# Attention operands loaded in two parts, two result buffers, and a rule for which product TensorE takes first

## The diff under test

The operands of a unit are loaded in two parts: the first 512 columns, which group 0 of the unit needs, and the other 1536, on which a semaphore of their own tells. Maximum products wait for the first part before group 0 and for the second before group 1. The loads of units 0 and 1 are now placed by the plan where they were fixed, except unit 0's, which comes first in both parts. The result y has two buffers in turn, each with its own semaphore, so that a result waits for the store of the one before the last. The plan's rule for TensorE changes: where both could start, a score product goes before a maximum product if the share of maximum products already given exceeds that of the score products by more than 0.06, otherwise a maximum product goes first. SyncE, ScalarE, VectorE and TensorE now wait at the start of a layer until GpSimd has cleared the old semaphores.

```diff
@@ -540,6 +540,7 @@
 SLOT_RING = 4
 WEIGHT_RING = 3
 TIE = 0.05
+LEAD = 0.06
 
 FIRST = {"turn_out": -1, "turn_q": -1, "peaks": 0, "scores": 1, "value": 2}
 LATE = {"out": 3, "down": 3, "turn_hidden": 4, "up": 4, "route": 4, "turn_x": 4}
@@ -547,6 +548,8 @@
 
 def attention_lanes(S, put, turns):
     m = q = 0
+    for part in range(2):
+        put("sp", "pair", ("pair", (1, part)), 2.5 if turns == 1 else 6.0, [], ("pair", 1, part), lands=12.0)
     for u in range(S.HG * S.B):
         if turns > 1:
             put("sp", "values", ("values", (u,)), 0.5, [("values", u - 1)] if u else [], ("staged", u), lands=8.0)
@@ -574,10 +577,13 @@
                 q += 1
             put("dve", "sums", ("sums_out", (u, g)), 0.69, [("value", q - 1)], ("sums", u, g))
             put("pe", "turn_out", ("turn_out", (u, g)), 0.45, [("sums", u, g)], ("turn_out", u, g), frees=("y", u, g))
-            put("dve", "sums", ("turn_out", (u, g)), 0.75, [("turn_out", u, g)], ("y", u, g))
-            put("sp", "store_y", ("store_y", (u, g)), 0.5, [("y", u, g)], None)
+            n = S.GB * u + g
+            put("dve", "sums", ("turn_out", (u, g)), 0.75, [("turn_out", u, g)] + ([("y stored", n - 2)] if n > 1 else []), ("y", u, g))
+            put("sp", "store_y", ("store_y", (u, g)), 0.5, [("y", u, g)], ("y stored", n), lands=12.0)
             if g == S.GB - 1 and u + 2 < S.HG * S.B:
-                put("sp", "pair", ("pair", (u + 2,)), 2.5 if turns == 1 else 6.0, [("scores", m - 1)], ("pair", u + 2), lands=8.0)
+                for part in range(2):
+                    put("sp", "pair", ("pair", (u + 2, part)), 2.5 if turns == 1 else 6.0, [("scores", m - 1)] if part == 0 else [],
+                        ("pair", u + 2, part), lands=6.0 + 6.0 * part)
             if g == S.GB - 1 and turns == 1 and u + 2 < S.HG * S.B:
                 put("sp", "values", ("values", (u + 2,)), 0.5, [("value", q - 1)], ("values", u + 2), lands=8.0)
 
@@ -591,9 +597,8 @@
                     w = TOK if c < g else (t + 1) * P
                     for j in range(4):
                         after = [("peak", k - MAX_BANKS)] if k >= MAX_BANKS else []
-                        opens = u > 1 and g == t == c == j == 0
-                        if opens:
-                            after.append(("pair", u))
+                        if u and g < 2 and t == c == j == 0:
+                            after.append(("pair", u, g))
                         put("pe", "peaks", ("peaks", (u, g, t, j, c, k)), w / 2400, after, ("peaks", k))
                         put("dve", "peak", ("peak", (u, g, t, j, c, k)), w / 960 + 0.155 + 0.05 * (c == g), [("peaks", k)], ("peak", k))
                         k += 1
@@ -779,7 +784,8 @@
                 return None
             able = [h for h in heads if h[0] <= min(heads)[0] + TIE]
             if engine == "pe":
-                return min(able, key=lambda h: FIRST.get(h[2], LATE.get(h[2], 5)))
+                ahead = share("peaks") - share("scores") > LEAD
+                return min(able, key=lambda h: {"peaks": ahead, "scores": not ahead}.get(h[2], FIRST.get(h[2], LATE.get(h[2], 5))))
             return min(able, key=lambda h: (h[2] == "peak", h[1]))
 
         while True:
@@ -955,7 +961,7 @@
         nm = sb("nm", [P, GT * 4])
         sumsT = sb("sumsT", [P, TOK])
         inv = sb("inv", [P, GT * 4])
-        y = sb("y", [P, GT, 4, HD])
+        y = [sb(f"y{n}", [P, GT, 4, HD]) for n in range(2)]
         acc = sb("acc", [P, GT, C])
         pick = sb("pick", [P, S.TILES, E])
         if stack:
@@ -1011,7 +1017,8 @@
         peak_full, peak_taken = sem("peak_full"), sem("peak_taken")
         shift_ready, causal_done, reach_set, ones_set = sem("shift_ready"), sem("causal_done"), sem("reach_set"), sem("ones_set")
         work_full, work_dve = sem("work_full"), sem("work_dve")
-        y_stored = sem("y_stored")
+        y_stored = [sem(f"y_stored{n}") for n in range(2)]
+        rest_in = [sem(f"rest_in{n}") for n in range(2)]
         chain, tick, setup = sem("chain"), sem("tick"), sem("setup")
         ff_stored = sem("ff_stored")
         work_act = sem("work_act")
@@ -1055,29 +1062,29 @@
 
         @block.sync
         def _(sp):
-            def load_pair(u):
+            sp.wait_ge(keep["cleared"], layer + 1)
+            apart(sp, tick)
+            def load_pair(u, part):
 
                 hg, b = divmod(u, S.B)
-                rows = slice(b * T, (b + 1) * T)
-                arrived = pair_in[u % 2]
+                cols = slice(TOK, T) if part else slice(0, TOK)
+                rows = slice(b * T + cols.start, b * T + cols.stop)
+                arrived = (rest_in if part else pair_in)[u % 2]
                 if stack:
-                    sp.dma_start(QT[u % 2][:, 0, :], d["qT0"][hg, :, rows]).then_inc(arrived, 16)
-                    if u == 0:
-                        sp.wait_ge(setup, 1)
-                        apart(sp, tick)
-                    elif u == 1:
-                        sp.wait_ge(ones_set, 2)
+                    sp.dma_start(QT[u % 2][:, 0, cols], d["qT0"][hg, :, rows]).then_inc(arrived, 16)
+                    if u < 2 and part == 0:
+                        sp.wait_ge(ones_set if u else setup, u + 1)
                         apart(sp, tick)
                     for j in range(4):
                         slot = slice(SLOT * j, SLOT * (j + 1))
-                        sp.dma_start(KZ[u % 2][slot, j, :], d["kT0"][hg, slot, rows]).then_inc(arrived, 16)
+                        sp.dma_start(KZ[u % 2][slot, j, cols], d["kT0"][hg, slot, rows]).then_inc(arrived, 16)
                 else:
                     heads = slice(hg % 2 * 4 * HD, (hg % 2 + 1) * 4 * HD)
                     for n, (q_part, k_part) in enumerate(PRODUCTS):
                         slot = slice(HD * n, HD * (n + 1))
-                        sp.dma_start(QT[u % 2][slot, :, :], d["qp"][q_part, hg // 2, heads, rows]
+                        sp.dma_start(QT[u % 2][slot, :, cols], d["qp"][q_part, hg // 2, heads, rows]
                                      .rearrange("(j e) t -> e j t", j=4)).then_inc(arrived, 16)
-                        sp.dma_start(KZ[u % 2][slot, :, :], d["kp"][k_part, hg // 2, heads, rows]
+                        sp.dma_start(KZ[u % 2][slot, :, cols], d["kp"][k_part, hg // 2, heads, rows]
                                      .rearrange("(j e) t -> e j t", j=4)).then_inc(arrived, 16)
 
             def load_values(u):
@@ -1102,18 +1109,19 @@
                 sp.dma_start(XT[c % 2][:], d[f"xnT{layer}"].rearrange("k p t -> p k t")[:, :, c * TOK:(c + 1) * TOK])\
                     .then_inc(group_in[c % 2], 16)
 
-            load_pair(0)
+            load_pair(0, 0)
             if stack:
-                for g in range(S.GB):
+                load_rows(0, 0)
+                load_pair(0, 1)
+                for g in range(1, S.GB):
                     load_rows(0, g)
                 load_values(0)
+                load_values(1)
+                load_shared1(sp, a, keep)
             else:
                 load_group(0)
+                load_pair(0, 1)
                 load_group(1)
-            load_pair(1)
-            if stack:
-                load_values(1)
-                load_shared1(sp, a, keep)
             for kind, args in plan.sp:
                 if kind == "store_y":
                     u, g = args
@@ -1121,12 +1129,13 @@
                     wait_freed(sp, ("y", u, g))
                     apart(sp, tick)
                     sp.dma_start(d[f"y{layer}"][hg, :, b * S.TB + g * GT:b * S.TB + (g + 1) * GT, :],
-                                 y[:].rearrange("p t h e -> p t (h e)")).then_inc(y_stored, 16)
+                                 y[(S.GB * u + g) % 2][:].rearrange("p t h e -> p t (h e)")).then_inc(y_stored[(S.GB * u + g) % 2], 16)
                 elif kind == "pair":
-                    u, = args
-                    sp.wait_ge(score_full, 4 * NQ * (u - 1))
-                    apart(sp, tick)
-                    load_pair(u)
+                    u, part = args
+                    if u > 1 and part == 0:
+                        sp.wait_ge(score_full, 4 * NQ * (u - 1))
+                        apart(sp, tick)
+                    load_pair(u, part)
                 elif kind == "values":
                     u, = args
                     if stack:
@@ -1248,7 +1257,8 @@
                     wait_full(sp, ("upped", KC * (c - 1) - 1))
                     apart(sp, tick)
                     load_group(c)
-            sp.wait_ge(y_stored, 16 * S.GB * UNITS)
+            for n in range(2):
+                sp.wait_ge(y_stored[n], 16 * S.GB * UNITS // 2)
             if stack:
                 for n in range(2):
                     sp.wait_ge(fo_stored[n], 16 * (S.TILES // 2))
@@ -1261,6 +1271,7 @@
         @block.gpsimd
         def _(pool_e):
             clear_stale(pool_e, keep["stale"])
+            pool_e.sem_inc(keep["cleared"], 1)
             if stack:
```

(18 more changed lines are left out.)

## The program it belongs to

```python
def layer(x):                                   # twice, with other weights
    xn = layernorm(x)
    scores = q(xn) @ k(xn).T * scale            # per batch and head, T x T  (layer 0: + q_dir * k_dir)
    scores = where(causal, scores, -inf)
    y = softmax(scores) @ v                     # causal attention
    ...                                         # layer 1: a second, linear attention on v[t+1] - y[t]
    return x + y @ wo + experts_top2(xn)        # layer 1: + a shared expert
```

## Where the time went without the edit

| what | before |
|---|---|
| median of three runs | 3092.25 us |
| the profiled execution's own time | 3094.73 us |
| its span | 3093.0 us |
| mean granted TensorE clock | 0.931 of full |
| TensorE (PE) busy | 2626.9 us, 85% |
| VectorE (DVE) busy | 2297.9 us, 74% |
| ScalarE (ACT) busy | 1572.0 us, 51% |
| queue q1 (the direct transfers) | 40.6% of 16 engines |

### One profiled run, no edit

The page is one execution under the profiler, slowest core; times in us unless marked ns, Lnnn a source line. Parts: engine busy times, 40 slices in busy tenths (PEclk is TensorE's granted clock), DMA queues, the critical chain, the costliest instruction groups (busy, mean ns, idle before and its releaser), DMA issues. The chain is left out here.

```text
span 3093.0 us, 50391 instructions
## 1 busy us (share of the span) xinstructions
PE 2626.9 (85%) x16658; PEld 1271.6 (41%) x16658; DVE 2297.9 (74%) x5728; ACT 1572.0 (51%) x3344; POOL 678.5 (22%) x862
## 2 busy tenths in 40 slices
PE   3639999999999999875845997989798969798699
PEld 2413554444444444213522333434343434342288
DVE  4869888888786969854875886878687858483366
ACT  1415666666666666662321544646464646466411
POOL 3246010111111110652122600001000000105654
PEclk8769999999999999997976998999899989899899
DMA  7564454444324241226878414132435262523664
GB/s 251 200 214 144 154 158 151 130 126 123 120 94 134 81 134 56 89 75 190 284 185 177 143 24 66 26 57 34 98 102 113 75 118 74 111 64 117 180 189 135
DMA packets 398539, 386.28 MB, mean 125 GB/s; under 512 B 106577, under 2 KB 351986, under 8 KB 397266
## 3 DMA queue, kind: packets, MB, share of 16 engines
q1 hardware_dynamic: 385122, 347.61, 40.6%
q0 software_dynamic: 13168, 35.55, 3.7%
HBM read 245.93 MB, written 137.12 MB: 124 GB/s over the span
## 5 line engine op out<-in xcount | busy, mean ns | idle before, releaser
L1344 ACT ACTIVATE layer_probs<-layer_score 128x512 f32<-128x512 f32 (+3 forms) x2560 | 1258.2, 534 | 972.7 <-PE layer_score L1565 905.9
L1421 DVE TENSOR_REDUCE layer_peaks<-layer_max 128x1 f32<-128x512 f32 x1536 | 968.7, 682 | 83.0 <-PE layer_max L1598 78.4
L1598 PE MATMUL layer_max<-layer_KZ,layer_QT 96*128 96x512 bf16 (+7 forms) x2560 | 808.2, 356 | 169.6 <-DMA layer_KZ<-kp 75.8
L1565 PE MATMUL layer_score<-layer_QT,layer_KZ 128*128 128x512 bf16 (+7 forms) x2560 | 815.0, 353 | 63.1 <-ACT layer_probs L1344 48.6
L1582 PE MATMUL layer_sums<-layer_probs,layer_V 128*32 128x512 f32 (+3 forms) x5120 | 586.4, 548 | 26.1 <-POOL layer_probs L1304 25.0
L1424 DVE CUSTOM_DVE_ANT_0 layer_max<-layer_max,layer_reach 128x128 f32<-128x128 f32 (+3 forms) x1024 | 481.7, 513 | 127.0 <-PE layer_max L1598 122.3
L1598 PEld LDWEIGHTS layer_max<-layer_KZ,layer_QT 128*128 128x128 bf16 (+1 forms) x2560 | 231.0, 98 | 650.7 <-DVE layer_peaks L1421 230.0
L1304 POOL TENSOR_SCALAR_AFFINE_SELECT layer_probs<-layer_probs 128x512 f32<-128x512 f32 x256 | 164.3, 643 | 1266.1 <-ACT layer_probs L1344 1265.7
L1565 PEld LDWEIGHTS layer_score<-layer_QT,layer_KZ 128*128 128x128 bf16 (+1 forms) x2560 | 241.3, 98 | 461.4 <-ACT layer_probs L1344 293.6
L1582 PEld LDWEIGHTS layer_sums<-layer_probs,layer_V 128*32 128x32 f32 x5120 | 115.4, 109 | 256.2 <-issue 198.8
L1667 PE MATMUL layer_work<-layer_w,layer_hT 128*128 128x256 f32 x536 | 157.1, 382 | 0.2 <-DVE layer_y L1464 0.2
(11 more groups left out here) (282 smaller groups left out, 2767.2 us busy)
## 6 DMA issues: line engine op xcount, KB each, us to landing
layer_w<-in_L_ffn_w SPq DMA_DIRECT2D x134, 512.0 KB, 4.2
layer_QT<-qp SPq DMA_DIRECT2D x48, 256.0 KB, 16.2
layer_KZ<-kp SPq DMA_DIRECT2D x48, 256.0 KB, 18.0
xs<-zeros SPq DMA_DIRECT2D x36, 256.0 KB, 3.0
layer_eg<-in_L_ffn_experts_gate SPq DMA_DIRECT2D x72, 128.0 KB, 2.1
layer_eu<-in_L_ffn_experts_up SPq DMA_DIRECT2D x72, 128.0 KB, 2.2
layer_ed<-in_L_ffn_experts_down SPq DMA_DIRECT2D x72, 128.0 KB, 2.2
layer_slot_x<-xs SPq DMA_DIRECT2D x18, 512.0 KB, 4.7
```

What stands on the lines that cost most here:

```text
L1344: nc.scalar.activation(probs[:, m // 4 % QUADS, j, q0:TOK], score_b[m % SCORE_BANKS][:, q0:TOK], ACT.Exp)\
L1421: nc.vector.tensor_reduce(peaks[:, 4 * t + j, ch:ch + 1], max_b[k % MAX_BANKS][:], AX_X, ALU.max)\
L1565: nc.tensor.matmul(dst[:, q0:TOK], keys, queries, start=True, stop=True).then_inc(score_full, 1)
L1598: nc.tensor.matmul(dst[:, 0:w], queries, keys, start=True, stop=True).then_inc(peak_full, 1)
```

## Expected

The prediction took TensorE to bound both attentions. Its terms, 95 + 5 + 12 + 10 - 18 = 104 us less, gave 2988 us, between 2945 and 3040 us, with chance 0.94 for faster by over 0.5%.

## On the chip

Run time went down by 4.8%.

| | before | after |
|---|---|---|
| median | 3096.35 us (four runs) | 2947.84 us (four runs) |
| range | 3089.63 to 3101.02 us | 2945.14 to 2950.0 us |
| span of the profiled execution | 3093.0 us | 2948.1 us |
| mean granted TensorE clock | 0.931 | 0.944 |

The ratio is 0.9522, with a 95% interval of 0.9498 to 0.9545: 148.5 us less between the medians.

The account below looks back on a forecast made before the run.

Parts of the forecast that it names:

- TensorE bounds the attention: Both layers' attentions: TensorE sets the pace, busy 76.22 of 77 us undisturbed, so nearly all time lost at stops returns.
- The stops on the store of y: Layer 1's attention: six VectorE waits, 85.8 us in all, plus TensorE's slow restart; two y buffers gain 95 us.
- The order of TensorE: Layer 1's two operand waits of 34.1 us mostly go, counted 5 us; shorter tails gain 10 us over both layers.
- Layer 0: Layer 0 has no stop on the store of y and hardly changes.
- The start of layer 1: TensorE waits 41.7 us for first operands; a quarter suffices to begin, but group 1 soon needs the rest: 12 us gained.
- waits that the stops had covered: Expert weights, slots and values still queue behind the operand load: 15 to 20 us lost, 18 in the sum.
- The strongest way to the other side: Both layers: scores wait for row maxima, 2 us in each of 64 groups, about 3116 us; chance of slower 0.03.

## Afterwards

### Why the prediction was right in its direction and short in its size

The main cause of the measured outcome is that VectorE no longer waits for the store of its result behind the next operands' load, and, second, that the maxima no longer run so far ahead that they have to wait for these operands. Two result buffers alone gained 69.6 us, the new order of TensorE alone 47.6 us, both together 139.7 us of the 148.5 us of the whole change.

The forecast was 104 us less, from a sum of five terms; the measured time is 148.5 us less and lies near the lower end of the range of 2945 to 3040 us.

**TensorE bounds the attention, so that time without a stop comes back.** Right. In layer 1 idle time of TensorE fell from 166.7 to 76.3 us, and eight stretches of 77 us in a row have it busy for 75.9 to 76.8 us, with loads in them too.

**The stops on the store of y, 95 us.** The mechanism was right: VectorE may not write y before the store behind the operands' load has landed, and TensorE stands with it. The size depends on what else is there: two buffers on top of the new order gained 3050.63 - 2958.59 = 92.0 us, on the old order only 69.6 us. The two traces with one buffer say why. Under the old order the six stops lasted 85.8 us, and the maxima also stood still for 23.6 and 41.0 us before units 6 and 7, with their operands on the way; a stop that falls into such a gap costs less. The clearest case is the gap before unit 7 in the kernel before, 2630.0 to 2671.0 us. TensorE's wait for the operands and VectorE's for the store ended within 0.4 us of each other there:

```profile
2669.97 0.50 PE L1598 MATMUL layer_max<-layer_KZ,layer_QT 96*128 96x128 bf16 x3 [17.81 <-DMA layer_KZ<-kp]
2670.34 0.42 DVE L1464 TENSOR_TENSOR layer_y<-layer_work,layer_inv 128x256 f32<-128x256 f32 x1 [18.11 <-DMA y<-layer_y]
```

With two buffers alone that stop was gone and the gap as long as before, 41.7 us. The other five stops lasted 85.8 - 18.1 = 67.7 us, close to the 69.6 us that two buffers alone gained. Under the new order there were no gaps, the six stops lasted 101.0 us, and 92.0 us came back. The hidden 18.1 us can account for most of the 22.5 us by which the two parts together gained more than the sum of each alone.

**The order of TensorE, 5 us for the waits and 10 us at the tails.** This is the term that was mis-sized. The order gained 47.6 us alone and 70.1 us on top of the two buffers (3028.67 - 2958.59). The prediction took the two waits of 34.1 us for the operands as overlapped by the stops on y, and so gave them almost no price of their own. One of them was (17.8 us, the pair of lines above); the other, 16.3 us, ended at 2501.9 us, before the next stop on y began at 2506.8 us. And a wait that coincides with another still stands when the other is taken away: with two buffers alone TensorE's waits for operands were 35.8 us, and the stretch with the two gaps held 38.8 us of idle TensorE, at a mean granted clock of 0.91 against 0.96 over the layer's attention with the order. The tail went from 114.3 to 67.8 us, but most of its time is work that had to be done somewhere; between the kernels with two buffers and whole loads its idle time fell only by 8 us.

**Layer 0, forecast to hardly change.** Its scores ended 16.1 us earlier (1379.5 against 1363.4 us). That is the order too: both kernels with the new order and whole loads have it by 19 to 21 us, while two buffers alone (1380.2 us) and the changed kernel with the old order (1379.0 us) do not. But in the changed kernel little of it reached layer 1, whose first maximum product came only 1.9 us sooner than with the old order (1601.5 against 1603.4 us). TensorE's wait between the layers for the experts' result was longer by 10 us. These are its rows, old order first:

```profile
PE mid_turn L2024 <- DMA mid_fg<-ff: 34.1, 1, 34.1
```

```profile
PE mid_turn L2024 <- DMA mid_fg<-ff: 44.2, 1, 44.2
```

**The start of layer 1, 12 us for the first quarter of the operands.** About right for the whole, as the sum of a larger gain and a loss. TensorE's first wait fell from 41.7 to 20.7 us. Against the kernel with whole loads and the rest of the change, the first maximum product came 14.8 us sooner (1601.5 against 1616.3 us), but the stretch from it to the last exponential was 6.2 us longer (1160.3 against 1154.1 us), and the whole gained 9 us, which the intervals do not tell from less. Under the old order, loads in two parts and the plan's new durations together were worth more, 3028.67 - 2996.89 = 31.8 us. In the traces 22.5 us of that lie at the start of layer 1 (1603.4 against 1625.9 us) and only 9.4 us behind it (1199.0 against 1208.4 us), although the gaps before units 6 and 7 fell from 23.8 and 41.7 us to 5.3 and 21.5 us, since the first quarter was enough to go on. So the loads in parts pay mainly where the layer starts; against the late gaps they are a second remedy, with little left to do once the order has removed them. Why the middle stretch became 6.2 us longer under the new order is open.

**Against this, 15 to 20 us of waits that the stops had covered.** This did not come. From 2002 to 2618 us of the changed kernel TensorE idled for 4.7 of 616 us, summed over eight windows. Weights, rows and values did queue behind the operands, and a store of y still took up to 22.0 us, but none of it stopped TensorE there.

**The strongest way to the other side, scores starved by maxima too close ahead.** It did not come either. With the new rule the maxima were still 77 to 108 ahead, of 160, at the end of the scores of each unit of layer 1 but the last, and TensorE's own waits for ScalarE in layer 1's attention were at most 0.5 us each.

### What to carry to other kernels

A wait on a store is worth a second buffer when the store shares its queue with a large load: look for the few long waits that come once a period, and ask what was issued just before the store. When two waits lie close together in time, do not write one off as covered by the other: take each away in turn, and expect the second to be worth more once the first is gone. A producer that was always preferred drifted here until its buffers ended; a limit on its lead starved nobody while it kept a margin (77 to 108 of 160), and saved both the stop at the buffer's end and part of the tail.

### What the runs showed of the hardware

A stop costs more than its length, as TensorE comes back at the lower clock. These are windows of the kernel before around one stop on y of 10.4 us (length, busy time of each engine with its instructions, granted clock, DMA share, GB/s; TensorE's is the first):

```profile
2020.00:2025.00 5.00, 5.00 (x33) 2.04 (x31) 3.94 (x8) 2.08 (x5) 0.00 (x0) 1.00 1.04 114
2025.00:2030.00 5.00, 0.28 (x2) 0.00 (x0) 0.00 (x0) 0.97 (x2) 0.00 (x0) 0.74 1.05 115
2030.00:2035.00 5.00, 0.10 (x1) 0.13 (x1) 0.64 (x2) 0.00 (x0) 0.00 (x0) 0.50 1.14 172
2035.00:2040.00 5.00, 5.00 (x16) 1.77 (x17) 3.06 (x5) 1.21 (x3) 0.00 (x0) 0.50 0.38 128
2040.00:2045.00 5.00, 5.00 (x27) 2.15 (x27) 3.30 (x13) 2.80 (x5) 0.00 (x0) 0.89 0.00 0
2045.00:2050.00 5.00, 4.98 (x25) 1.83 (x23) 4.44 (x9) 3.28 (x7) 0.63 (x1) 1.00 0.26 107
```

While it stood, the granted clock fell to 0.50 of full, 1.2 GHz; the first 5 us of work afterwards ran at that level, with 16 instructions where 33 went in the 5 us before the stop, and the next 5 us at 0.89 on average. By the Trainium skill, "TensorE: Matmul & The Clock Gate", section "What's actually happening", the gate passes fewer clock pulses to the array depending on how busy it has been; the trace agrees, 0.50 after an idle stretch and 1.00 again after work. Busy time alone hides this, since TensorE is "busy" for 5.00 of 5.00 us at half the clock.

The delay of a small store by a large load is in the queue and not in the store: 2.0 us is its median time to landing before, 27.7 us its longest.

```profile
L1123 SPq DMA_DIRECT2D y<-layer_y x64: 319/332/25029, 238.2 to 2910.1; - x64
...
DMA to landing us min/median/max: 1.8/2.0/27.7
```

The Trainium skill, "DMA: Bandwidth & Descriptors", section "Queues, rings and completion order", says that each DMA engine takes the descriptors of one ring in ring order, so that a store issued behind twelve loads on SyncE's queue has them in front of it; the trace agrees with its 27.7 us. No run issued the store from another engine's queue, so whether that would have done as well as a second buffer is open.

The load can also hold up the engine that issues. Issuing a store of y took SyncE 0.332 us at the median and 25.029 us at the longest (the row above, in ns), and SyncE issued nothing else meanwhile. One of the six stops, of 7.2 us, ended 3.0 us after its store was issued, so that store was quick, but it was issued 34.4 us after y had been written (2476.5 us). In between stood, behind the operands' load, an issue of expert weights that alone lasted 22.68 us:

```profile
2479.32 22.68 SPq L1164 DMA_DIRECT2D layer_eg<-in_L_ffn_experts_gate  x1
...
2510.94 0.40 SPq L1123 DMA_DIRECT2D y<-layer_y  x1
2513.96 0.42 DVE L1464 TENSOR_TENSOR layer_y<-layer_work,layer_inv 128x256 f32<-128x256 f32 x1 [7.17 <-DMA y<-layer_y]
```
